# Another order of VectorE's side work in the first FFN of a two-layer transformer kernel

**Trace summary.** The page is one execution under the profiler, slowest core; times in us unless marked ns, Lnnn a source line. Parts: engine busy times, 40 slices in busy tenths (PEclk is TensorE's granted clock), DMA queues, the critical chain, the costliest instruction groups (busy, mean ns, idle before and its releaser), DMA issues.

```text
span 905.4 us, 11025 instructions
## 1 busy us (share of the span) xinstructions
PE 863.1 (95%) x4017; PEld 412.5 (46%) x4017; DVE 589.0 (65%) x870; ACT 488.5 (54%) x614; POOL 341.9 (38%) x197
## 2 busy tenths in 40 slices
PE   7999999999997999699899999989999999999996
PEld 4556444444443444244345554434444444444444
DVE  1477978888998799968685867688831432242245
ACT  4778787777875787577652445777730322022110
POOL 0454645769556756486573200345500000000000
PEclk9999999999999999899999999999999999999999
DMA  9950822412143043511320000242110011000101
GB/s 348 416 241 0 312 66 56 68 50 70 36 88 91 32 97 73 133 33 33 70 65 1 1 1 0 54 84 53 32 33 1 18 31 47 0 1 1 47 35 58
DMA packets 84149, 65.08 MB, mean 72 GB/s; under 512 B 75392, under 2 KB 76416, under 8 KB 81280
## 3 DMA queue, kind: packets, MB, share of 16 engines
q1 hardware_dynamic: 83520, 63.34, 24.1%
q10 hardware_dynamic: 576, 1.05, 0.4%
HBM read 42.09 MB, written 4.19 MB: 51 GB/s over the span
## 4 chain that ended last, share of the span: by engine, by line
PE 59%; DVE 16%; DVEq 10%; issue 7%; ACT 3%; POOL 3%; DMA 2%; SPq 1%; ACTq 0%; POOLq 0%
PE bank L1089 12%; PE bank L1080 12%; PE bank L1174 12%; DVEq L1397 8%; DVE big L1396 4%; PE bank L965 4%; PE bank L1146 4%; DVE w_reg L1358 3%; PE bank L1017 3%; PE bank L998 3%; PE bank L1040 3%; PE bank L977 2%; DVE sring L1376 2%; PE bank L1009 1%; PE bank L949 1%
## 5 line engine op out<-in xcount | busy, mean ns | idle before, releaser
L1089 PE MATMUL bank<-x_reg,big 128*128 128x512 f16 x1040 | 243.8, 381 | 12.2 <-DVE sring L1376 5.9
L1080 PE MATMUL bank<-x_reg,big 128*128 128x512 f16 x1040 | 242.5, 379 | 0.4 <-ACT sring L781 0.4
L1089 PEld LDWEIGHTS bank<-x_reg,big 128*128 128x128 fp8e4 (+1 forms) x1040 | 101.3, 98 | 138.8 <-DVE sring L1376 8.3
L1080 PEld LDWEIGHTS bank<-x_reg,big 128*128 128x128 fp8e4 (+1 forms) x1040 | 101.9, 98 | 125.6 <-issue 4.4
L632 POOL TENSOR_TENSOR attn<-sring,attn 128x512 f16<-128x512 f32 x64 | 106.6, 1666 | 105.9 <-ACT attn L791 101.8
L1146 PE MATMUL bank<-big,attn 128*128 128x512 fp8e4 x512 | 123.9, 386 | 8.8 <-POOL attn L632 5.3
L781 ACT ACTIVATE sring<-bank,g_sc 128x512 f32<-128x512 f32 x108 | 73.1, 677 | 99.4 <-PE bank L1080 99.2
L1396 DVE TENSOR_TENSOR big<-big,attn 128x1408 f32<-128x1408 f32 x44 | 84.9, 1929 | 0.6
L1376 DVE SCALAR_TENSOR_TENSOR sring<-bank,u_sc,sring 128x512 f32<-128x512 f32 x74 | 54.5, 736 | 46.6 <-PE bank L1089 25.8
L1146 PEld LDWEIGHTS bank<-big,attn 128*128 128x128 f16 x512 | 49.9, 99 | 73.1 <-POOL attn L632 10.7
L613 POOL TENSOR_SCALAR attn<-big 128x1408 uint8<-128x1408 f32 x36 | 66.7, 1854 | 29.0 <-ACT attn L765 18.6
(11 more groups left out here) (173 smaller groups left out, 1061.4 us busy)
## 6 DMA issues: line engine op xcount, KB each, us to landing
big<-w_in SPq DMA_DIRECT2D x24, 704.0 KB, 4.3
big<-gate_T_in SPq DMA_DIRECT2D x4, 1024.0 KB, 11.3
big<-up_T_in SPq DMA_DIRECT2D x4, 1024.0 KB, 21.7
x_nat<-x_nat_in SPq DMA_DIRECT2D x4, 1024.0 KB, 22.1
big<-down_T_in SPq DMA_DIRECT2D x4, 1024.0 KB, 19.8
x_reg<-x_T_in SPq DMA_DIRECT2D x3, 1024.0 KB, 19.8
out<-x_nat SPq DMA_DIRECT2D x3, 1024.0 KB, 3.9
x_reg<-x_T_in ACTq DMA_DIRECT2D x4, 256.0 KB, 6.0
```

Source lines behind the costliest of these rows:

```text
L1080: m = pe.matmul(gate_ps(n)[:, :], w, x, start=(i == 0), stop=(i == len(ops[0]) - 1))
L1089: m = pe.matmul(up_ps(n)[:, :], w, x, start=(i == 0), stop=(i == len(ops[1]) - 1))
```

**Old kernel.**

- median of three runs: 907.23 us
- the profiled execution: 907.18 us, span 905.4 us
- TensorE busy: 863.1 us, 95%
- VectorE busy: 589.0 us, 65%
- ScalarE busy: 488.5 us, 54%
- GpSimd busy: 341.9 us, 38%
- the first FFN: from 108 to 473 us

**Task.**

```python
def _bitlinear(x, w, scale):
    w_abs = jnp.abs(w)
    thr = jnp.mean(w_abs) * 0.7
    wq = jnp.sign(w) * (w_abs > thr).astype(w.dtype)
    return jnp.einsum('bsd,od->bso', x, wq * scale)
...
def nf4_quant_dequant(w):
    flat = w.reshape(-1, 64)
    absmax = jnp.max(jnp.abs(flat), axis=1, keepdims=True)
    normalized = flat / jnp.where(absmax == 0, 1.0, absmax)
    idx = jnp.searchsorted((NF4_CODE[:-1] + NF4_CODE[1:]) * 0.5, normalized)
    return (NF4_CODE[idx] * absmax).reshape(w.shape)
...
x = _layernorm(x + attn0(x))
x = _layernorm(x + down(silu(gate(x)) * up(x)))      # ternary
x = _layernorm(x + attn1(x))
x = _layernorm(x + w3(silu(w1(x)) * w2(x)))          # NF4
```

**Change tried.** The number of steps for each of the 64 tiles now stands in a table (76 in all, as before) in place of a rule. The pieces of x are given tile by tile in place of four tiles in a row, the lower halves of stripes 0 to 7 have tiles of their own, and the maxima and scales are at other tiles. `scale_y` takes the banks in the order 3, 0, 1, 2 for the first three batches, and TensorE waits for each bank ahead of its first matmul, where it waited for all four.

```diff
--- before.py
+++ after.py
@@ -79,14 +79,14 @@
 
 
 
-
-STEPS0 = NQ * 9 + 4
+STEP_COUNT = (0, 0, 0, 2, 2, 1, 0, 1, 1, 1, 1, 1, 2, 2, 1, 2,
+              0, 1, 2, 1, 1, 1, 1, 2, 1, 1, 1, 2, 2, 0, 2, 2,
+              0, 0, 2, 0, 2, 1, 0, 2, 1, 0, 1, 2, 2, 2, 2, 1,
+              0, 1, 2, 2, 0, 2, 1, 2, 1, 1, 1, 1, 1, 2, 2, 2)
+STEPS0 = sum(STEP_COUNT)
 STEPS1 = NQ * 12 - STEPS0
-ONE_STEP = [n for n in range(3, N0) if n % NT0]
-TWO_STEPS = [n for n in range(5, NT0, 3)] + [NT0 * b + j for b in range(1, B) for j in (3, 8, 10, 12, 14)[:4 + (b > 1)]]
-CUM0 = [sum(i <= n for i in ONE_STEP + TWO_STEPS) for n in range(N0)]
+CUM0 = [sum(STEP_COUNT[:n + 1]) for n in range(N0)]
 CUM1 = [STEPS0 + min(STEPS1, max(0, STEPS1 * (n - 2) // 14)) for n in range(N1)]
-assert CUM0[-1] == STEPS0
 
 
 def steps_at(phase, n):
@@ -105,20 +105,35 @@
 DONE_AT = [tile_of(NQ * s + NQ - 1) for s in range(12)]
 
 
-X_AT = [(0, 3, 1), (0, 9, 2), (0, 20, 3), (0, 27, 4), (0, 43, 5), (0, 58, 6), (1, 3, 9), (1, 8, 10), (1, 23, 11)]
+X_AT = [(0, (3, 5, 6, 7), 1),
+        (0, (8, 15, 17, 23), 2),
+        (0, (28, 29, 31, 32), 3),
+        (0, (35, 38, 40, 41), 4),
+        (0, (42, 48, 50, 56), 5),
+        (0, (58, 59, 60, 62), 6),
+        (1, (3, 4, 5, 6), 9), (1, (8, 9, 10, 11), 10), (1, (23, 24, 25, 26), 11)]
 X_NUM = {i: k for k, (_, _, i) in enumerate(X_AT)}
-X_TILES = {(phase, n + t): (TT * k + t, i, t) for k, (phase, n, i) in enumerate(X_AT) for t in range(TT)}
-
-W_AT = {(0, n + 3) if (phase, s < NSTR) == (0, True) else (1, 2) if phase == 0 else (1, n + 2): s
-        for s, (phase, n) in enumerate(DONE_AT)}
+X_TILES = {(phase, at[t]): (TT * k + t, i, t) for k, (phase, at, i) in enumerate(X_AT) for t in range(TT)}
+
+W12_AT = (14, 19, 26, 33, 41, 47, 52, 59)
+W_AT = {(0, n): s for s, n in enumerate(W12_AT)} | {
+    (1, 2) if phase == 0 else (1, n + 2): s for s, (phase, n) in enumerate(DONE_AT) if s >= NSTR}
 
 
 ROWS_AT = 8
 LAST_X_AT = 18
 
-MAX_AT = {3: 1, 5: 2, 7: 3, 13: 4, 24: 5, 26: 6, 28: 7}
-MAX3_AT = {42: 0, 44: 1, 46: 2, 48: 3}
-AM3_AT = (41, 43, 45, 47)
+MAX_AT = {3: 1, 6: 2, 7: 3, 11: 4, 12: 5, 17: 6, 25: 7}
+MAX3_AT = {36: 0, 41: 1, 43: 2, 50: 3}
+
+AM3_AT = (35, 39, 42, 48)
+
+
+W1_AT, W2_AT, WQ_MAX_AT, WQ_SCALE_AT, WQ_LOW_AT, W3_AT = 8, 30, 10, 26, 34, 58
+
+
+
+Y_ORDER = (3, 0, 1, 2)
 
 
 def lo_on_pool(l, n):
@@ -527,7 +542,7 @@
             for n in range(2, N0):
                 next_stripe(0, n)
                 transposes(0, n)
-                if n == 30:
+                if n == max(MAX_AT) + 1:
                     sp.wait_ge(v_am, NSTR)
                     sp.dma_start(wraw1, io["wqkv1"]).then_inc(s_wraw1, 16)
                 if n in AM3_AT:
@@ -583,7 +598,7 @@
                 else:
                     pool.wait_ge(at[0].xlo, KT)
                 for t in tiles:
-                    pool.wait_ge(ff[0].y_rd, TT * b + t + 1)
+                    pool.wait_ge(ff[0].y_rd, TT * (b + 1))
                     pool.tensor_tensor(x_tile(b, t), x_tile(b, t), xs[b][:, t * H:(t + 1) * H], ALU.add).then_inc(p_add, 1)
 
             def norm(s):
@@ -869,7 +884,7 @@
                 heights(steps[1:])
                 if j in (8, 9):
                     normalize(3 + b, B - 1 if b == 0 else b - 1, (0, 1) if j == 8 else (2, 3))
-                if n == 39:
+                if n == WQ_LOW_AT - 1:
                     act.wait_ge(s_wraw1, 16)
                     act.wait_ge(v_wsc, 1)
                     act.activation(wq_h, wraw1, ACT.Copy, scale=fac[:, 7:8]).then_inc(a_wq, 1)
@@ -1135,12 +1150,14 @@
                     pe.wait_ge(at[0].y_rd, B * TT)
                     pe.wait_ge(a_tern, NCH)
                 elif j == 0:
-                    pe.wait_ge(f.y_rd, 4 * b)
                     if b in (1, 3):
+                        pe.wait_ge(f.y_rd, 4 * (b - 1) + Y_ORDER.index(3) + 1)
                         max_row(b // 2)
                 wait_lo(pe, 0, n)
                 for part, ring in enumerate((hring, lring)):
                     for t in range(TT):
+                        if j == 0 and b and part == 0:
+                            pe.wait_ge(f.y_rd, 4 * (b - 1) + Y_ORDER.index(t) + 1)
                         if j == 0 and b in (1, 3) and part == 0 and t == 3:
                             pe.wait_ge(v_max, b // 2 + 1)
                         m = pe.matmul(Y[t][:, :], ring[n % 3][:, t * P:(t + 1) * P], td[:, j, :],
@@ -1472,7 +1489,7 @@
 
             def scale_y(b):
                 dve.wait_ge(ff[0].d_mm, NT0 * (b + 1))
-                for t in range(TT):
+                for t in Y_ORDER if b < B - 1 else range(TT):
                     TTo(xs[b][:, t * H:(t + 1) * H], Y[t][:, :], sc_bc[:, :], ALU.mult).then_inc(ff[0].y_rd, 1)
                 dve.drain()
 
@@ -1548,19 +1565,19 @@
                     rsqrt(3 + b, slice(0, TT)).then_inc(ln_st, 1)
                 if n in MAX_AT:
                     absmax(MAX_AT[n])
-                if n == 10:
+                if n == W1_AT:
                     w12_scales(0)
-                if n == 30:
+                if n == W2_AT:
                     w12_scales(1)
-                if n == 9:
+                if n == WQ_MAX_AT:
                     wqkv1_max()
-                if n == NT0 + 4:
+                if n == WQ_SCALE_AT:
                     wqkv1_scale()
-                if n == 40:
+                if n == WQ_LOW_AT:
                     wqkv1_low()
                 if n in MAX3_AT:
                     absmax3(MAX3_AT[n])
-                if n == 56:
+                if n == W3_AT:
                     w3_scales()
 
             lower(0, N0 - 1)
```

**Forecast.** The prediction took VectorE, not TensorE, to bound the ends of the second and third batch. Spreading its work would cut the first FFN's loss from 29 to 14 us, a gain of 15 us, from 907.2 to 892 us (range 883 to 902).

**Outcome.** About level: a run takes 0.31% less time than it did.

The changed kernel takes 904.45 us (median of 12 runs, 903.18 to 906.12), the kernel before 907.49 us in the same comparison (12 runs). The ratio is 0.9969, with a 95% interval of 0.9958 to 0.998: 3 us faster, where 15 us were forecast.

The account below looks back on a forecast made before the run.

Parts of the forecast that it names:

- the sum of the losses after the change: First FFN: 5 us in the first batch, 1 second, 3 third, 2 end, 3 other engines and transfers: 14 in place of 29.
- VectorE bounds the ends of the second and third batch: 240 to 290 and 340 to 400 us: TensorE loses 7.9 and 11.0 us, VectorE being busy 47.7 and 51.3 us.
- The first border costs 4 to 5 us, because a block maximum now stands ahead of the row maximum: Tile 17: a maximum of about 2.6 us precedes the row maximum TensorE needs, so 4 to 5 us of loss stay.
- Three microseconds of loss in the third batch: Third batch of the first FFN: about 3 us of loss remain after the change.
- Two microseconds at the end: End of the first FFN: 2 us of loss after the change; 7 us estimated before for last batch and attention border.
- Three microseconds for ScalarE, GpSimd and transfers: First FFN: 3 us of loss set aside for transfers, ScalarE and GpSimd, now nearer to the pace.
- All 76 steps are additions of 1.93 us, and stay so: VectorE in the first FFN: the change removes no work; 76 steps of 1.93 us stay and are only spread.
- A gain from waiting bank by bank: Borders, where TensorE waited 5.4 and 3.4 us for scaled sums: it may go on up to 1.8 us earlier.

**Why the prediction was wrong: the direction held, the size was five times too large.**

The forecast was 892 us (883 to 902) from 907.2 us, a gain of 15 us; measured were 904.45 us, a gain of 3 us.

The step that failed is the sum of the losses after the change. A loss is what a stretch of tiles takes beyond 5.18 us a tile, the pitch when TensorE waits for nothing. It gave 3 us to the third batch and 2 us to the end, and set 3 us aside for transfers, ScalarE and GpSimd together. The traces show 11.1 us in the third batch, and 5.6 us in the last batch with a wait of 3.9 us for the keys of the second attention behind it.

The main cause: the forecast took each operation of VectorE at a fixed duration and weighed the new order against VectorE alone, and the new order runs into GpSimd. With the side work spread out, VectorE's additions ran beside GpSimd's two large products for 30.5 us in place of 10.6 and became longer, and in the third batch TensorE waited for GpSimd, up to 3.7 us at a time. With GpSimd's two large products cut to one block of 22 (in the eight stripes of the first two matrices), the changed kernel took 887.05 us, 17.4 us less, and its loss in the first FFN fell from 22.8 to 5.7 us. The kernel before with the same cut took 894.69 us, 12.8 us less. The new order is worth 7.6 us there, and 3 us with GpSimd's full work. This is 4.6 us of the 12 us that are missing, and even with GpSimd relieved the order brings half of the forecast. The others that were found are a late load (3.4 us, perhaps part of the 4.6, as it cost nothing with GpSimd relieved) and the steps ahead of the keys (3.3 us more than before the change).

Point by point:

- *VectorE bounds the ends of the second and third batch.* Right for the second, in mechanism too: against the pitch of the tiles, VectorE's product of tile 30 came 8.5 us late before the change and 3.2 us after it, and 1.0 us was lost in the batch, as forecast, in place of 9.8. Waiting for each bank by itself, in the old order of work, left this batch's loss at 9.7 us, so the order made the gain. For the third batch it was not the whole of it: GpSimd's work bounds it too.
- *The first border costs 4 to 5 us, because a block maximum now stands ahead of the row maximum.* Right in size, with some luck: 5.1 us by tile 17, of which some 1.5 us are a fall of the clock that another run of the same instructions did not have (3.6 us). With this maximum at tile 19 it was 1.4 us. But taking it away made the kernel hardly faster (903.12 us): the loss was back at 5.7 us by tile 33. VectorE was as late by then as before, and TensorE had waited 3.0 us for GpSimd's halves in tiles 20 to 31.
- *Three microseconds of loss in the third batch.* This step failed: it was 11.1 us. Two things were not counted. The load of `w3` for tile 43 now stands behind six transposing transfers in the queue and held VectorE for 4.2 us; issued one tile earlier, the kernel took 901.1 us, 3.4 us less. And tiles 43 to 46 hold two steps each beside two large products and the lower halves on GpSimd; 7.5 us of loss stayed with the load moved, and 3.6 us with GpSimd relieved.
- *Two microseconds at the end.* Failed: 5.6 us in the last batch (0.9 us with GpSimd relieved) and 3.3 us more than before ahead of the second attention. Four steps and a piece of x stand between VectorE's last product of silu and up and the keys, 10.3 us of VectorE in place of 6.8. With the load issued early, moving two of these steps away brought the keys 3.2 us forward and the end nowhere: the next additions of VectorE met GpSimd's and took 6.14 us in place of 2.49, and the kernel, in which the maximum of tile 17 was moved as well, took 903.32 us, against 901.1 with the early load alone.
- *Three microseconds for ScalarE, GpSimd and transfers.* This term of the sum was mis-sized as well. The load alone was 3.4 us, and GpSimd's products make 4.6 us of difference between the two orders (7.6 less 3). These two do not simply add up, since with GpSimd relieved the load no longer cost TensorE anything (1.2 us of loss by tile 43 and by tile 44).
- *All 76 steps are additions of 1.93 us, and stay so.* Only 66 are; the first step of each stripe, ten of them, is a scaling of about 1 us. The additions rose from 1.94 to 2.13 us on average, 12.4 us over the 66. The lower halves of x fell from 1.45 to 1.17 us, 6.7 us over 24. Of the slack that spreading should have used, about 6 us went into longer operations.
- *A gain from waiting bank by bank.* The waits for scaled sums fell from 8.8 to 0.4 us. By itself, in the old order, this gave 905.44 us (ratio 0.9972, 0.9956 to 0.9987), which can't be told from the whole change (0.9969, 0.9958 to 0.998) by times. In its trace it gained 1.5 us at one border and lost it again by tile 60.

The Trainium skill, on the page "SBUF — State Buffer", section "Who interferes with whom", says that a VectorE instruction with two inputs in SBUF contends with a GpSimd instruction that reads SBUF, and that `tensor_reduce` on trn2 does not. The traces agree: the additions (two inputs in SBUF) went from 1.94 to 2.13 us on average, the maxima stayed at 1.61 us though they ran beside GpSimd, and the product of silu with up, whose one input is in PSUM, stayed at 0.74 us.

Open: how much of the 17.4 us of relief is shorter additions and how much is GpSimd's pace was not separated, since one edit took away both. The new order without the waits for each bank was not run. Why the start of the first FFN differs by up to 1.5 us between profiles was not studied.

**What to carry to other kernels.**

When side work is spread evenly to fill one engine's gaps, count the other engines per stretch too, and take an operation's duration as it is with the other engine at work beside it, not as the mean of a trace with more room. A load that must be there for an early operation belongs ahead of the bulk transfers of its queue; look at the queue's order, not only at the tile number. A loss removed ahead of a stretch in which an engine is full comes back in that stretch; test a single wait by the time at the end, not by the wait.

**What the runs showed of the hardware.**

An addition of 1408 float32 columns with both inputs in SBUF took 1.61 us where GpSimd did nothing (8 of the 66 before the change) and up to 3.96 us beside GpSimd's products. All additions of over 3 us in this FFN, two before the change and seven after it, began while one of GpSimd's large products was running. Each ended 1.48 or 1.49 us after that product's end, nearly the whole 1.61 us of an addition alone, so hardly anything of it was done beside the product. Over the 66 additions of the first FFN the time above 1.61 us came to 22 us before, 34.5 us after, and 21 us in the changed kernel with GpSimd relieved. GpSimd was slowed as well: GpSimd's product by the inverse maxima (first row before the change, second row after; busy us, mean ns) took 2.88 us and then 3.19 us.

```profile
L596 POOL TENSOR_TENSOR big<-big,rc 128x1408 f32<-128x1408 f32 x10 | 28.8, 2875 | 0.0
```

```profile
L611 POOL TENSOR_TENSOR big<-big,rc 128x1408 f32<-128x1408 f32 x10 | 31.9, 3190 | 0.0
```

A short wait of TensorE can cost more than itself. At the first border TensorE idled 2.3 us for the row maximum, in the changed kernel and in the one with the load moved. In the first the granted clock was 0.52 in the next 3 us, the lower of the two levels of 1.2 and 2.4 GHz for nearly all of it, and in the second it stayed at 1.00. The loss by tile 17 was 5.1 us in the one and 3.6 us in the other. The changed kernel, then the one with the load moved:

```profile
197.00:200.00 3.00, 2.53 (x7) 0.91 (x8) 2.74 (x5) 1.73 (x2) 2.25 (x2) 0.52 0.00 0
```

```profile
197.00:200.00 3.00, 2.43 (x12) 1.16 (x13) 2.74 (x5) 1.63 (x2) 2.25 (x2) 1.00 0.00 0
```

The program is the same up to that point, so this share of a border's loss, 1.5 us, is not fixed by the order of the work.
